# Where the queries of ten heads are made in a decoder layer with cross-attention, and how its first norm gets its epsilon

### What is the reference?

```python
def _layernorm(x, axis=-1, eps=1e-05):
    m = jnp.mean(x, axis=axis, keepdims=True)
    v = jnp.var(x, axis=axis, keepdims=True)
    return (x - m) / jnp.sqrt(v + eps)

def _L0_xattn_ref(text_hidden, vision_tokens, vision_mask, Wq, Wk, Wv, Wo):
    # 16 heads, 8 kv heads, head dim 128; text (8, 56, 256), context (8, 1500, 128)
    q = (text_hidden @ Wq).reshape(B, T_text, N_HEADS, HEAD_DIM).transpose(0, 2, 1, 3)
    k = (vision_tokens @ Wk).reshape(B, T_vis, N_KV_HEADS, HEAD_DIM).transpose(0, 2, 1, 3)
    v = (vision_tokens @ Wv).reshape(B, T_vis, N_KV_HEADS, HEAD_DIM).transpose(0, 2, 1, 3)
    k = jnp.repeat(k, GROUPS, axis=1)
    v = jnp.repeat(v, GROUPS, axis=1)
    scores = jnp.einsum('bhtd,bhsd->bhts', q, k) / scale
    scores = jnp.where(mask, scores, -jnp.inf)
    attn = jax.nn.softmax(scores, axis=-1)
    out = jnp.einsum('bhts,bhsd->bhtd', attn, v)
    ...
    return out @ Wo

x = _layernorm(x + _L0_attn_ref(x, w_qkv, w_proj, b_proj))
x = _layernorm(x + _L0_xattn_ref(x, ctx_1024, mask, Wq, Wk, Wv, Wo))
x = _layernorm(x + _L0_ffn_ref(x, ...))     # 64 experts, top 6, and a shared one
```

### Which lines change?

Only heads 0 to 5 keep their place in the front. Heads 6 to 15 are made in steps 0 to 4 of the loop (3, 2, 2, 2 and 1 of them), behind the step's score, in banks 6 and 7. For this their M and x1T16 move to the memory of the fourth context buffer and of oT; so the third context is split, and oT's padding set to zero, only once the queries of all heads are made. Contexts: batch 1 is transposed in steps 4, 5 and 6 instead of 2, 3 and 4; context 1 is split once the first norm is out; the load of context 4 moves into the loop. All four later W2 fills stand before the queries. The epsilon of a norm is the bias of the square root, not an addition of its own, and the square root's table is loaded before the first W2 copy. The two halves of x's padding are set apart.

```diff
-         ("cT", NB, "av"), ("W2", 2, "b"), ("Qt", 16, "b"), ("W2", 2, "b")]
+         ("cT", NB, "av"), ("W2", 4, "b"), ("Qt", 6, "b")]
...
+def heads_at_step(n):
+    at = {0: range(6, 9), 1: range(9, 11), 2: range(11, 13), 3: range(13, 15), 4: range(15, 16)}
+    return at.get(n, ())
+
+def heads_of_tile(n):
+    return (P * (n + 1) - 1) // N + 1
...
+    if c == 1:
+        at = {4: (0, 6), 5: (1, 7), 6: (2, 6)}
... sync engine
-            for b in (3, 4):
-                for part in range(3):
-                    load_context(b, part)
+            for part in range(3):
+                load_context(3, part)
...
-                if 5 <= b + 3 < B and 3 <= j < 6:
+                if 4 <= b + 3 < B and 3 <= j < 6:
                     load_context(b + 3, j - 3)
... GpSimd
-            for b in range(2):
-                split_context(b)
-                spread_mask(b)
-            for b in (2, 3):
-                split_context(b)
+            split_context(0)
+            spread_mask(0)
+            pool.wait_ge(ln_out, NT)
+            split_context(1)
+            spread_mask(1)
+            split_context(2)
             pool.wait_ge(scored, 1)
...
+            pool.wait_ge(q_filled, LATE_HEADS)
+            nc.gpsimd.memset(oT[:].rearrange(...)[:, :, N:HALF], 0.0).then_inc(oT_zero, 1)
+            split_context(3)
... TensorE
-            for h in range(QH):
-                o = fill("Qt", h)
+            for h in range(FIRST_HEADS):
+                multiply_x1(fill("Qt", h), h).then_inc(filled, 1)
+
+            def late_queries(h):
+                k = h - FIRST_HEADS
+                if k < 2:
+                    front_wait(pe, "W2", LATE_W2[-1])
+                else:
+                    pe.wait_ge(q_low, k - 1)
+                multiply_x1(ps[:, 6 + h % 2], h).then_inc(q_filled, 1)
... score(n)
+                if 2 <= n < QT:
+                    pe.wait_ge(q_low, heads_of_tile(n) - FIRST_HEADS)
... the loop
-            front_wait(pe, "Qt", QH - 1)
             for n in range(TILES):
-                if n == 1:
-                    front_wait(pe, "W2", LATE_W2[-1])
+                if n < 2:
+                    front_wait(pe, "Qt", NB * n + 2)
                 score(n)
+                for h in heads_at_step(n):
+                    late_queries(h)
... ScalarE
-                nc.scalar.activation(sd[:, tiles], ve[:, tiles], ACT.Sqrt).then_inc(ln_std, 1)
+                act.wait_ge(eps_set, 1)
+                nc.scalar.activation(sd[:, tiles], mv[:, tiles, 1], ACT.Sqrt, bias=eps[:, 0:1]).then_inc(ln_std, 1)
...
+            nc.scalar.activation(warm[:, 6:7], ident[:, 0:1], ACT.Sqrt)
             for i in EARLY_W2:
... the loop
             for n in range(TILES):
+                for h in heads_at_step(n):
+                    act.wait_ge(q_filled, h - FIRST_HEADS + 1)
+                    high_query(h, ps[:, 6 + h % 2]).then_inc(q_high, 1)
                 if job_end(n) is not None:
... VectorE
-                chained(last)
-                nc.vector.tensor_scalar(ve[:, tiles], mv[:, tiles, 1], LN_EPS, None, ALU.add).then_inc(ln_var, 1)
+                last.then_inc(ln_var, 1)
... the loop
                 if n >= 2:
                     low_half_of_p(n - 2)
+                for h in heads_at_step(n):
+                    dve.wait_ge(q_high, h - FIRST_HEADS + 1)
+                    low_query(h, ps[:, 6 + h % 2]).then_inc(q_low, 1)
```

More of the change, by code:

```diff
@@ L75 @@
 JOINT = JOBS - 2
-EARLY_W2, MIDDLE_W2, LATE_W2 = range(4), range(4, 6), range(6, 8)
+EARLY_W2, LATE_W2 = range(4), range(4, 8)
+FIRST_HEADS = 6
+LATE_HEADS = QH - FIRST_HEADS
 class Fills:
@@ L130, in context_at_step @@
     c, j = n // QT + 1, n % QT
-    at = {4: (0, 6), 5: (1, 6), 6: (2, 6)} if c % 2 == 0 else {2: (0, 7), 3: (1, 7), 4 if c == 1 else 6: (2, 7 if c == 1 else 6)}
-    return (c, *at[j]) if c < B and j in at else None
+    if c == 1:
+        at = {4: (0, 6), 5: (1, 7), 6: (2, 6)}
+    elif c % 2:
+        at = {2: (0, 7), 3: (1, 7), 6: (2, 6)}
+    else:
+        at = {4: (0, 6), 5: (1, 6), 6: (2, 6)}
+    return (c, *at[j]) if c < B and j in at else None
+def heads_at_step(n):
[3 more added lines that the diff above has]
+    return (P * (n + 1) - 1) // N + 1
 def job_end(n):
@@ L185, in decoder_kernel @@
         v_aug = cut([NT, LH, VW], F32, 4)
-        x1T16 = cut([CC, 2, NT * P], F16, 2)
-        x1T16 = x1T16.rearrange("p c a t -> p a c t")
-        M = wq_in.bitcast(F16).rearrange("p s (h b c) -> p s h b c", b=CC, c=D)
+        M_first = wq_in.bitcast(F16).rearrange("p s (h b c) -> p s h b c", b=CC, c=D)
         cut = carver(ra)
@@ L231, in decoder_kernel, with M @@
         oT = sb("oT", [P, 2, QH, P], F16)
+        spare = c16[:, 3].rearrange("p s k d -> p (s k d)")
+        M_middle = spare[:, 0:4 * CC * D].rearrange("p (s h b c) -> p s h b c", s=2, h=2, b=CC)
+        x1T16 = spare[:, 4 * CC * D:].rearrange("p (a c t) -> p a c t", a=2, c=CC)
+        M_last = oT[:].rearrange("p s h t -> p (s h t)").rearrange("p (s h b c) -> p s h b c", s=2, h=8, b=CC)
+        def M(half, h, n=1):
+            if h < FIRST_HEADS:
+                return M_first[:, half, h:h + n]
+            if h < 8:
+                return M_middle[:, half, h - 6:h - 6 + n]
+            return M_last[:, half, h - 8:h - 8 + n]
         x_sb = sb("x_sb", [P, NT, C], F32)
@@ L246, in decoder_kernel @@
         flag = sb("flag", [P, 2], F32)
-        warm = sb("warm", [P, 6], F32)
+        warm = sb("warm", [P, 7], F32)
         st = sb("st", [P, NT, 6], F32)
         mv = sb("mv", [P, NT, 2], F32)
-        ve = sb("ve", [P, NT], F32)
+        eps = sb("eps", [P, 1], F32)
         sd = sb("sd", [P, NT], F32)
@@ L298, in decoder_kernel @@
         cT_trans, cT_copied = sem("cT_trans"), sem("cT_copied")
+        q_filled, q_high, q_low = sem("q_filled"), sem("q_high"), sem("q_low")
         out_dma = [sem("out_dma0"), sem("out_dma1")]
@@ L312, in decoder_kernel @@
         ln_var, ln_std, ln_out = sem("ln_var"), sem("ln_std"), sem("ln_out")
-        ao_ready = sem("ao_ready")
+        ao_ready, eps_set = sem("ao_ready"), sem("eps_set")
         ctx_high = sem("ctx_high")
@@ L353, in _ @@
                              w_qkv.rearrange("(g p) c -> p g c", p=P)[:, 3 * half:3 * half + 3, :]).then_inc(wqkv_dma[half], 16)
-            sp.wait_ge(pads_zero, 1)
             for k in range(2):
+                sp.wait_ge(pads_zero, k + 1)
                 sp.dma_start(x_sb[HALF * k:HALF * k + N, :, :],
@@ L509, in spread_mask @@
                 nc.gpsimd.tensor_scalar(mb[:, b % 2, :], m_in, BIG, -BIG, ALU.mult, ALU.add).then_inc(mask_bias, 1)
-            nc.gpsimd.memset(oT[:], 0.0).then_inc(oT_zero, 1)
             pool.wait_ge(filled, front.at("xT", CC - 1) + 1)
@@ L522, in _ @@
             nc.gpsimd.memset(PL[:, :, SK:SKP], 0.0).then_inc(p_pad, 1)
+            pool.wait_ge(q_filled, LATE_HEADS)
+            nc.gpsimd.memset(oT[:].rearrange("p s h (k t) -> p (s h k) t", t=HALF)[:, :, N:HALF], 0.0).then_inc(oT_zero, 1)
+            split_context(3)
             for b in range(2, B):
@@ L727, in _ @@
                 transpose_context(fill("cT", u).bitcast(F16), 0, u).then_inc(filled, 1)
-            for i in MIDDLE_W2:
+            for i in LATE_W2:
                 multiply_W2(i)
@@ L734, in _, with multiply_x1 @@
             front_wait(pe, "x1T", 1)
-            for h in range(QH):
-                o = fill("Qt", h)
+            def multiply_x1(o, h):
                 for n, (c, mh, xh) in enumerate(PASSES):
-                    last = nc.tensor.matmul(o[:, 0:B * N], M[:, mh, h, c, :],
+                    last = nc.tensor.matmul(o[:, 0:B * N], M(mh, h)[:, 0, c, :],
                                             x1T16[:, xh, c, :].rearrange("p (b t) -> p b t", t=HALF)[:, :, 0:N],
                                             start=(n == 0), stop=(n == len(PASSES) - 1))
-                last.then_inc(filled, 1)
-            for i in LATE_W2:
-                multiply_W2(i)
+                return last
+            for h in range(FIRST_HEADS):
[4 more added lines that the diff above has]
+                    front_wait(pe, "W2", LATE_W2[-1])
+                else:
+                    pe.wait_ge(q_low, k - 1)
+                multiply_x1(ps[:, 6 + h % 2], h).then_inc(q_filled, 1)
             def score(n):
@@ L766, in next_context @@
                         pe.wait_ge(oT_low, 2 * (c - 2) + 1 if bank == 6 else 2 * (c - 3) + 2)
+                    else:
+                        pe.wait_ge(q_low, LATE_HEADS - 1)
+                elif c == 1:
+                    pe.wait_ge(q_low, LATE_HEADS)
+                    if u == 2:
+                        pe.wait_ge(cT_copied, 1)
                 elif u == 2 and c % 2 and c >= 3:
@@ L1122, in _ @@
             for i in range(8):
-                nc.scalar.mul(M[:, 0, 2 * i:2 * i + 2].rearrange("p a b c -> p (a b c)"), take("M", i),
+                nc.scalar.mul(M(0, 2 * i, 2).rearrange("p a b c -> p (a b c)"), take("M", i),
```

(28 more changed lines are left out.)

### What does the profiler show before the change?

The page is one execution under the profiler, slowest core; times in us unless marked ns, Lnnn a source line. Parts: engine busy times, 40 slices in busy tenths (PEclk is TensorE's granted clock), DMA queues, the critical chain, the costliest instruction groups (busy, mean ns, idle before and its releaser), DMA issues.

```text
span 452.9 us, 7672 instructions
## 1 busy us (share of the span) xinstructions
PE 420.4 (93%) x2812; PEld 243.6 (54%) x2812; DVE 353.2 (78%) x676; ACT 279.9 (62%) x377; POOL 65.1 (14%) x60
## 2 busy tenths in 40 slices
PE   7997998688998999999999999999998999999992
PEld 4696654333554554455555456555685555555551
DVE  4498757999899879999999898879769555555444
ACT  4545746978959857969859788867524333333323
POOL 6255440010050041050050010000301000000000
PEclk9999999999999999999999999999999999999997
DMA  8943320999979999999999999999998999999201
GB/s 233 380 120 111 117 77 1 195 181 209 183 146 197 192 180 205 216 203 187 220 195 200 152 213 188 202 151 187 197 274 198 257 255 271 241 256 251 48 1 41
DMA packets 234765, 83.03 MB, mean 183 GB/s; under 512 B 194472, under 2 KB 234216, under 8 KB 234472
## 3 DMA queue, kind: packets, MB, share of 16 engines
q1 hardware_dynamic: 234490, 82.31, 88.9%
q10 hardware_dynamic: 238, 0.23, 0.1%
HBM read 33.83 MB, written 0.46 MB: 76 GB/s over the span
## 4 chain that ended last, share of the span: by engine, by line
PE 57%; DVE 23%; DMA 7%; ACT 5%; SPq 4%; issue 2%; DVEq 0%; ACTq 0%
DVE ra L1462 9%; PE ps L793 9%; DVE ra L1437 8%; DMA ra<-ra 6%; PE ps L1007 6%; PE ps L1034 5%; PE ps L965 5%; PE ps L738 4%; PE ps L756 3%; PE ps L757 3%; PE ps L758 3%; PE ps L1018 3%; PE ps L805 2%; PE ps L842 2%; SPq L395 2%
## 5 line engine op out<-in xcount | busy, mean ns | idle before, releaser
L1462 DVE SCALAR_TENSOR_TENSOR ra<-ra,rr 128x1500 f16<-128x1500 f32 x56 | 108.6, 1940 | 7.3 <-DMA ra<-ra 4.4
L1162 ACT ACTIVATE ra<-ra,nm 128x1500 f32<-128x1500 f32 x56 | 86.5, 1545 | 30.9 <-DVE nm L1437 30.7
L793 PE MATMUL ps<-ra,c 128*128 128x448 f16 x504 | 104.5, 356 | 1.0 <-DVE oT L1470 0.7
L1437 DVE CUSTOM_DVE_ANT_0 ra<-ps,rb 128x1500 f32<-128x1500 f32 x56 | 96.3, 1720 | 6.5 <-PE ps L758 4.8
L1171 ACT ACTIVATE ra<-ra,rr 128x1500 f16<-128x1500 f32 x56 | 86.0, 1535 | 15.8 <-issue 15.7
L793 PEld LDWEIGHTS ps<-ra,c 128*128 128x128 f16 x504 | 48.6, 98 | 46.4 <-issue 3.2
L756 PE MATMUL ps<-rb,rc 128*128 128x500 f16 x168 | 63.2, 376 | 5.7 <-DVE nm L1437 4.0
L757 PE MATMUL ps<-rb,rc 128*128 128x500 f16 x168 | 62.9, 374 | 0.0
L758 PE MATMUL ps<-rb,rc 128*128 128x500 f16 x168 | 62.7, 374 | 0.0
L1255 ACT ACTIVATE rb<-ps 128x96 f32<-128x96 f32 x32 | 8.0, 251 | 51.7 <-PE ps L1007 51.7
L500 POOL CAST c<-rb 128x1536 f16<-128x1536 f32 x8 | 11.7, 1465 | 136.8 <-DMA rb<-in_ctx 105.1
(11 more groups left out here) (203 smaller groups left out, 577.2 us busy)
## 6 DMA issues: line engine op xcount, KB each, us to landing
ra<-in_L_ffn_w_gate SPq DMA_DIRECT2D x6, 768.0 KB, 5.5
ra<-in_L_ffn_w_up SPq DMA_DIRECT2D x6, 768.0 KB, 7.7
ra<-in_L_ffn_w_down SPq DMA_DIRECT2D x6, 768.0 KB, 10.3
rb<-in_ctx SPq DMA_DIRECT2D x16, 256.0 KB
ra<-in_L_xattn_Wq SPq DMA_DIRECT2D x1, 2048.0 KB, 11.5
ra<-in_L_xattn_Wo SPq DMA_DIRECT2D x1, 2048.0 KB, 19.2
ra<-ra SPq DMA_TRANSPOSE x124, 4.2
rb<-in_ctx SPq DMA_DIRECT2D x8, 192.0 KB
```

The lines of the kernel that those rows point to most:

```text
L793: last = nc.tensor.matmul(o, c16[:, (g // 2) % 4, ch, t, :], PT[:, ph, t, cols], start=(t == 0 and ch == 0 and ph == 0), stop=(t == KT - 1 ...
L1162: nc.scalar.activation(sc[:, n % 3, :], sc[:, n % 3, :], ACT.Exp, bias=nm[:, n % 3:n % 3 + 1], scale=-1.0, accum_out=rs[:, n % 3:n % 3 + 1 ...
L1437: nc.vector.tensor_tensor_reduce(out=sc[:, n % 3, :].rearrange("p (k s) -> p k s", s=KB), in0=ps[:, NB * (n % 2):NB * (n % 2 + 1), 0:KB], ...
L1462: nc.vector.scalar_tensor_tensor(PL[:, m % 2, 0:SK], sc[:, m % 3, :], rr[:, m % 3:m % 3 + 1], PH[:, m % 2, 0:SK], ALU.mult, ALU.subtract). ...
```

### How long did it take before?

| | us |
|---|---|
| median of 3 runs | 455.62 (455.13 to 457.76) |
| profiled execution | 454.67 |
| its span | 452.9 |
| TensorE busy | 420.4 (93%) |
| VectorE busy | 353.2 (78%) |
| ScalarE busy | 279.9 (62%) |
| GpSimd busy | 65.1 (14%) |

### Faster or slower?

Faster: a run takes 1.0% less time than it did.

The changed kernel takes 449.92 us (448.89 to 451.83, five runs) against 455.62 us (452.77 to 457.76, five runs). The ratio on record is 0.9898, with a 95% interval of 0.9867 to 0.9929; the two medians divide to 0.9875, inside that interval. The profiled execution has a span of 448.2 us against 452.9 us. TensorE's busy time is the same (420.6 and 420.4 us).

A forecast was written before the change was run, and what follows sets the result against it. TensorE's queries were taken to bound the front, VectorE's masking and low halves the early loop steps. From 455.6 us, 3 (late heads), 1 (first norm), 0.5 (later norms) and 0.5 (lull) came off: 450.6 us, range 446.5 to 454.5 us.

The forecast's parts named there:

- Ten heads leave the front: Front, before the first score: ten heads' queries at 1.14 us each leave TensorE's chain, so the first score starts 11.4 us sooner.
- Most of it comes back by the first weighing: Loop, first score to the first attention output: fifth step's mask about 8 us later after the first score; some 3 stay.
- Why it comes back: Early loop steps: each late head adds 0.62 us on VectorE, ten 6.2 us; in-order queues also lose the quick start.
- The third context's late split costs 0.5 us: Loop: the third context is split while VectorE computes low halves, which costs another 0.5 us.
- The norm wins 1 us, since its operations will meet the same subtraction: First norm: the added epsilon took 1.98 us, but the normalising operations will meet GpSimd's 3.10 us subtraction; 1 us counted.
- The three later norms win 0.5 us: Three later norms: each loses one small operation, 0.5 us won in all.
- A shorter lull of TensorE before 110 us: Loop before 110 us: a shorter lull of TensorE may give 0.5 us.
- The lead stays from the first weighing on: Loop from the first attention output, 110.47 us before the change: TensorE goes on without gaps; some 3 of 11.4 us stay.
- The slower outcome, near 459 us: Transpose queue: fourth context's load, waiting for the late split, delays transposes two steps or more; slower by over 1%, chance 0.08.

### Why was the prediction right in its time and wrong in some of its terms?

The forecast was 450.6 us, the measured time is 449.92 us against 455.62 us, and the ratio is 0.9898 (0.9867 to 0.9929). The main cause of the outcome: two parts of about equal size, an earlier first norm and ten heads' queries moved out of the front. With the norm's part alone (epsilon as bias of the square root, its table loaded sooner, the second context split behind the norm) the kernel took 452.05 us, and with the ten late heads alone 452.2 us, against 454.32 us for the kernel before on the same chip; the ratios 0.9949 (0.9917 to 0.9981) and 0.9948 (0.9923 to 0.9972) multiply to 0.9897. Steps of the loop are counted from 0.

- **Ten heads leave the front: right.** The step was that ten heads of 1.14 us each stand on the chain ahead of the first score, 11.4 us. With this part alone the first score started 12.6 us sooner, 1.1 us of it from an addition that met less of GpSimd's work.
- **Most of it comes back by the first weighing: right in size.** The step gave 8 us up to the fifth step's mask and 0.5 us more for a late split of the third context; the traces have 6.9 us at the mask of step 4, 8.1 us at that of step 5 (26.5 us from the first score to it against 18.4 us) and 8.5 us by the mask of step 10. Part of this fit is luck: 0.9 us of the 8.1 us belongs to the split, which the step counted apart.
- **Why it comes back: half right.** The step put 6.2 us on VectorE's casts and the rest on the order of the queues. With the low casts cut from 0.62 to 0.19 us, the stretch from the first score to the mask of step 10 fell by 1.25 us only, from 47.3 to 46.1 us, as TensorE's own 4.17 us a step (a score of 1.9 us, two heads of 1.14 us) then set the pace. The term that failed is VectorE as the main limit: before, TensorE had room in these steps (busy 7.1 of 10 us from 75 to 85 us), and the ten heads filled it (9.45 of 10 us from 70 to 80 us). The order of the queues is real: with two heads in step 0 instead of three, the second mask started 1.55 us sooner.
- **The third context's late split costs 0.5 us: too small.** In the changed kernel two one-element products of VectorE beside GpSimd's cast and subtraction took 1.10 and 0.71 us instead of 0.16 us each, 1.5 us more together, and these waits stand on the chain. No run takes the split alone away.
- **The norm wins 1 us, since its operations will meet the same subtraction: wrong, and the one large miss.** The step priced the subtraction that the trace before shows beside the norm. It was that of context 1, which the change itself moves behind the norm. The norm became 2.6 us shorter, from 4.98 to 2.36 us. With the split moved alone the untouched addition took 0.17 us instead of 1.97 us, but the table load of 1.28 us came to light and only 1.3 us were won; with epsilon and table alone 1.6 us were won, and the first of the four normalising operations waited for GpSimd's mask, so that the four took 2.39 us instead of 1.38 us.
- **The three later norms win 0.5 us: not borne out.** With the norm's part alone the lead was 2.6 us at the last mask of the loop and 2.7 us at the end, so they win about 0.1 us. (The changed kernel goes from 3.8 to 4.7 us there, but its lead is 5.2 us at the second norm already.)
- **A shorter lull of TensorE before 110 us, 0.5 us: not borne out as an effect of the change.** The lower clock at 110 us had cost 1.0 us in the trace before (12.8 us from the mask of step 10 to that of step 13, against 11.7 us). It was gone from the changed kernel's trace, but also from those with either part of the change alone. One at 88 us came and cost nothing: with the norm's part undone the clock stayed at 1.00 there and the stretch was 47.3 us all the same.
- **The lead stays from the first weighing on: wrong.** It was 6.0 us at step 10, 7.4 us at step 20 (with that 1.0 us of the other trace's clock in it), 3.8 us at step 55 and 4.7 us at the end. From 150 to 230 us TensorE idles 5.2 us in the changed kernel and 2.4 us in the kernel before. From step 10 to step 55 the lead shrank from 3.05 to 2.6 us with the norm's part alone, and from 4.15 to 1.6 us with the late queries alone. So it is the late queries whose lead is lost here: of the 3 us that the step left them, as step 10 has it (4.15 less the 1.1 us of the addition), about half goes later. The chain of the changed kernel runs there through DMA transposes and low halves that waited for them, and the DMA engines' share is 1.07 to 1.08 in both. GpSimd's splits and masks hold three low halves from 160 to 232 us for 1.25 us more than before. That the transposes are what takes the lead back was read, not tested, and the late queries' part also moves context loads and the transposes of batch 1 in the same queue: the cause stays open.
- **The slower outcome, near 459 us, if a context load held up the transposes by two steps: did not come.** From the mask of step 5 to that of step 10 it is 20.8 us in the changed kernel and 20.4 us in the one before.

The time came out in part by luck, as two misses nearly cancelled: the norm's part brought 2.3 us where its two terms gave 1.5 us, and the late heads 2.1 us where 3 us, or 3.5 us with the lull, were expected. Both together are 4.4 us; the whole change has 5.7 us by the medians and 4.6 us by the ratio (1.02% of 455 us), so what lies between is within the measurement.

GpSimd beside VectorE is what a rule of the Trainium skill describes, in "SBUF — State Buffer", section "Who interferes with whom": a VectorE operation in a two-port mode, or one with two SBUF inputs against a GpSimd operation that reads SBUF, needs ports shared with GpSimd, which are an exclusive lock, and the one that comes second fully blocks. The traces agree: an addition over 4 elements took 1.97 us and ended with the subtraction (42.90 and 42.88 us), while the aggregates (0.38 us) and, with epsilon and table alone, the additions with an input in PSUM (0.42 us) went on beside it. The same skill, in "ScalarE: Activation LUTs", section "What ACT_TABLE_LOAD costs", gives about 1283 ns for the load, as measured here, and 2.66 us in all for a switch with a drain; here, with the split moved alone, ScalarE's operation before ended 0.02 us ahead of the load and the square root followed within 0.01 us, so the switch took 1.3 us, and the measurement decides.

### What carries over to other kernels?

When an operation on a few elements shows a time in microseconds, look at what GpSimd does beside it before pricing its removal, and check whether the same change moves that neighbour; removing one cost (the addition) can bring up the one hidden behind it (the table). Work moved from a front into the gaps of a loop is worth only what the loop's other engines leave free: price each step by every engine it touches and by the place in each in-order queue, here 11.4 us out of the front and 2.1 us kept. Move what frees a shared bank last in a step and you hold the next step of the engine that waits for it.

### What did the runs show of the hardware that was not expected?

With two late heads in each of steps 0 to 4 instead of 3, 2, 2, 2 and 1, a 2.3 us idle of TensorE was followed by 3 us at a granted clock of 0.50, in which a matmul of 500 columns took 0.42 us instead of 0.21 us. That kernel took 451.71 us (ratio 0.9938, 0.9914 to 0.9962) where the uneven spread has 0.9898 (0.9867 to 0.9929), the two compared with the kernel before on different chips. An idle of this length does not always bring the fall: TensorE idled 2.67 us in the changed kernel and the clock fell to 0.52 (90 to 92 us), it idled 2.68 us at the same place with the norm's part undone and the clock stayed at 1.00, and it idled 2.8 us once more in the kernel with two heads a step, at 86 to 89 us, without a fall. What tips it is open. And GpSimd itself is held as well: its subtraction in the loop took 4.60 us instead of 3.10 us beside VectorE's low half.
